# A two-layer transformer kernel: down products over 128 rows with zeroed rows, and two biases moved

## The diff under test

In the second part of each down product (expert and shared) all 128 rows are contracted in place of 64 or 48; GpSimd zeroes rows 64 to 127 of the four operands after each attention, layer 1's rest weights are padded from 48 to 64 rows in memory, and the shared product waits for the zeroing. V's bias is no longer added to V; it is added to y transposed where that is copied to `xT` (the softmax weights sum to one). VectorE waits for that bias before its first work. The output bias is written into PSUM banks 4 to 7 by four one-row matmuls of 512 columns, two ahead of the last transposes of the attention and two behind them, and the output product accumulates onto it. The broadcast loads of both biases go.

```diff
-            sp.dma_start(bias_qk[:, :, :], a["bqk"]).then_inc(S("bias_qkv"), 16)
-            row_of(bias_v, "bv", S("bias_qkv"))
+            sp.dma_start(bias_qkv[:, :, :], a["bqkv"]).then_inc(S("bias_qkv"), 16)
...
-                                row_of(bias_o, "bo", S("bias_o"))
+                                sp.dma_start(bias_o2[:, :, :], a["bo"].rearrange("(o a n) -> o a n", o=1, a=1)
+                                             .broadcast_to([1, 2, D])).then_inc(S("bias_o"), 16)
...
-                    sp.dma_start(w_rest[0:rest, r, :], a[f"dn{L}"][bass.ds(e, 1)].rearrange("o p n -> (o p) n"))\
+                    sp.dma_start(w_rest[0:HALF, r, :], a[f"dn{L}"][bass.ds(e, 1)].rearrange("o p n -> (o p) n"))\
...
                 ch.link(pool.memset(rows, 0.0))
+                f = SFULL[L]
+                pool.memset(acts[HALF:P, f * T:(f + 1) * T], 0.0).then_inc(S("zero_rest"), 1)
+                pool.memset(w_sdn[HALF:P, f, :], 0.0).then_inc(S("zero_rest"), 1)
+                pool.memset(eact[HALF:P, :, P:2 * P], 0.0).then_inc(S("zero_rest"), 1)
+                pool.memset(w_rest[HALF:P, :, :], 0.0).then_inc(S("zero_rest"), 1)
...
-                if L == 0:
-                    pe.wait_ge(S("bias_qkv"), 32)
...
-                                       start=(k == 0), stop=(k == KD - 1 and L == 1))
-                    if L == 0:
-                        mm = pe.matmul(dst, ones_row[:, :], bias_v[0:1, :], start=False, stop=True)
+                                       start=(k == 0), stop=(k == KD - 1))
...
+                def seed_output(bank):
+                    pe.matmul(ps[:, bank, :], ones_row[:, :], bias_o2[:, :, :], start=True, stop=False)
...
                 for x in SCHEDULE:
+                    if L == 0 and x == SCHEDULE[-1]:
+                        pe.wait_ge(S("exp0"), 2 * NSTEP * NG)
+                        pe.wait_ge(S("bias_o"), 48)
+                        seed_output(4)
+                        seed_output(5)
...
+                if L == 0:
+                    seed_output(6)
+                    seed_output(7)
                 units_out = (S(f"unit_out{L}"), EMPTIED[-1])
...
-                                       start=(k == 0), stop=(k == KD - 1 and L == 1))
-                    if L == 0:
-                        mm = pe.matmul(dst, ones_row[:, :], bias_o[0:1, :], start=False, stop=True)
+                                       start=(k == 0 and L == 1),
+                                       stop=(k == KD - 1 and (L == 1 or i % 2 == 1)))
...
+                pe.wait_ge(S("zero_rest"), 4 * (L + 1))
...
-                        rows_j = P if j < SFULL[L] else srest
-                        mm = pe.matmul(ps[:, 6 + i % 2, 0:D], actv[0:rows_j, j, i * P:(i + 1) * P],
-                                       w_sdn[0:rows_j, j, :], start=(j == 0), stop=(j == nsc - 1))
+                        mm = pe.matmul(ps[:, 6 + i % 2, 0:D], actv[:, j, i * P:(i + 1) * P], w_sdn[:, j, :],
+                                       start=(j == 0), stop=(j == nsc - 1))
...
-                    mm = pe.matmul(ps[:, 4 + r % 2, 0:D], eact[0:erest, r % 2, P:2 * P], w_rest[0:erest, w, :],
+                    mm = pe.matmul(ps[:, 4 + r % 2, 0:D], eact[:, r % 2, P:2 * P], w_rest[:, w, :],
...
+                        if tag == "y0":
+                            ins = nc.scalar.activation(xT[:, k, 0:CH], ps[:, k, :], ACT.Identity,
+                                                       bias=bias_qkv[:, 2, k:k + 1])
...
-                srest, erest = SHARED[L] - SFULL[L] * P, INTER[L] - P
+                srest, erest = SHARED[L] - SFULL[L] * P, HALF
...
+                    if tag == "y0":
+                        ins = v.tensor_scalar(xT[:, k, CH:T], ps[:, KD + k, :], bias_qkv[:, 2, k:k + 1], None, ALU.add)
...
             halves = (list(range(0, TPC)), list(range(TPC, NT)))
+            dve.wait_ge(S("bias_qkv"), 16)
             for L in range(2):
```

More of the change, by code:

```diff
@@ L271, in build @@
         w_o = sb("w_o", [P, KD, D])
-        bias_qk = sb("bias_qk", [P, 2, KD])
-        bias_v = sb("bias_v", [P, D])
-        bias_o = sb("bias_o", [P, D])
+        bias_qkv = sb("bias_qkv", [P, 3, KD])
+        bias_o2 = sb("bias_o2", [1, 2, D])
         cos_t = sb("cos_t", [P, T])
@@ L475, in _ @@
                     zero_outs()
-                rest = INTER[L] - P
                 def weights_in(r, e):
@@ L779, in _ @@
                 pe.wait_ge(S(f"exp{L}"), 2 * NSTEP * NG)
-                if L == 0:
-                    pe.wait_ge(S("bias_o"), 48)
                 for i in range(NT):
@@ L940, in xT_copy @@
                         act.wait_ge(S("turned"), NC * turned(tag) + k + 1)
-                        nc.scalar.activation(xT[:, k, 0:CH], ps[:, k, :], ACT.Copy).then_inc(S("xT_act"), 1)
+                        if tag == "y0":
+                            ins = nc.scalar.activation(xT[:, k, 0:CH], ps[:, k, :], ACT.Identity,
+                                                       bias=bias_qkv[:, 2, k:k + 1])
+                        else:
+                            ins = nc.scalar.activation(xT[:, k, 0:CH], ps[:, k, :], ACT.Copy)
+                        ins.then_inc(S("xT_act"), 1)
                 def norm(i, dst, src):
@@ L961, in _ @@
                 if L == 0:
-                    act.wait_ge(S("bias_qkv"), 32)
+                    act.wait_ge(S("bias_qkv"), 16)
                 def qk_out(m):
@@ L971, in qk_out @@
                             if L == 0:
-                                ins = nc.scalar.activation(dst, src, ACT.Identity, bias=bias_qk[:, j, m:m + 1])
+                                ins = nc.scalar.activation(dst, src, ACT.Identity, bias=bias_qkv[:, j, m:m + 1])
                             else:
@@ L1184, in xT_copy @@
                     dve.wait_ge(S("turned"), NC * turned(tag) + KD + k + 1)
-                    v.tensor_copy(xT[:, k, CH:T], ps[:, KD + k, :]).then_inc(S("xT_dve"), 1)
+                    if tag == "y0":
+                        ins = v.tensor_scalar(xT[:, k, CH:T], ps[:, KD + k, :], bias_qkv[:, 2, k:k + 1], None, ALU.add)
+                    else:
+                        ins = v.tensor_copy(xT[:, k, CH:T], ps[:, KD + k, :])
+                    ins.then_inc(S("xT_dve"), 1)
             halves = (list(range(0, TPC)), list(range(TPC, NT)))
+            dve.wait_ge(S("bias_qkv"), 16)
             for L in range(2):
@@ L1533 @@
     d["wo1"] = g["L1_attn_wo"].T
-    d["bqk"] = np.stack([by_four(g[f"L0_attn_{n}"].reshape(D)).reshape(KD, P) for n in ("bq", "bk")]).transpose(2, 0, 1)
-    d["bv"] = g["L0_attn_bv"].reshape(D)
+    d["bqkv"] = np.stack([f(g[f"L0_attn_{n}"].reshape(D)).reshape(KD, P)
+                          for n, f in (("bq", by_four), ("bk", by_four), ("bv", np.asarray))]).transpose(2, 0, 1)
     d["bo"] = g["L0_attn_bo"]
@@ L1559 @@
     d["dn0"] = down0[:, P:]
-    d["dn1"] = g["L1_ffn_w_down"][:, P:]
+    d["dn1"] = np.pad(g["L1_ffn_w_down"][:, P:], ((0, 0), (0, HALF - (INTER[1] - P)), (0, 0)))
     d["sgu0"] = up(g["L0_ffn_shared_gate_w"].T, g["L0_ffn_shared_up_w"].T)
```

## The computation

```
x = x + layernorm(attention0(layernorm(x)))   # q, k, v = x W + b;  y = softmax(q k^T / 4, causal) v;  y Wo + bo
x = x + layernorm(experts0(layernorm(x)))     # 4 of 32:  gate * (silu(x Wg) * (x Wu)) Wd,  + shared expert
x = x + layernorm(attention1(layernorm(x)))   # rotary, no biases
x = x + layernorm(experts1(layernorm(x)))     # RMS norm inside, 4 of 32, shared expert, inner residual
```

## Where the time went without the edit

| | |
|---|---|
| time, median of 3 (lowest to highest) | 946.65 us (946.18 to 947.49) |
| profiled execution: its own time, its span | 955.26 us, 953.4 us |
| busy: PE, PEld, DVE, ACT, POOL | 750.7, 442.3, 495.8, 342.5, 276.5 us |
| DMA moved | 109.00 MB, mean 114 GB/s |
| expert up products (L899): x1152 | 155.1 us busy, mean 288 ns |
| expert down products, 128 rows (L910): x192 | 63.1 us busy, mean 412 ns |
| expert down products, 64 or 48 rows (L912): x192 | 69.2 us busy, mean 441 ns |
| one-row bias matmuls of V (L693) and output (L790): x16 each | 5.6 us busy, mean 426 ns each |
| GpSimd's gather (L621) and scatter (L628): x96 each | mean 1024 and 1011 ns |
| transfer of the Q and K biases (L426), issue to landing | 6.7 us |

### One profiled run, no edit

One profiled execution on the slowest core, in us unless ns is written; L12 is line 12 of the kernel. 1 busy time (PEld: TensorE's weight loads), 2 busy tenths in 40 slices (PEclk: granted clock), 3 DMA queues, 4 the chain that ended last, 5 costly groups with the idle time before them and its releaser, 6 DMA issues. The chain is left out here.

```text
span 953.4 us, 14195 instructions
## 1 busy us (share of the span) xinstructions
PE 750.7 (79%) x4419; PEld 442.3 (46%) x4419; DVE 495.8 (52%) x1370; ACT 342.5 (36%) x726; POOL 276.5 (29%) x303
## 2 busy tenths in 40 slices
PE   4979999858797987978860668999982999988850
PEld 2533443336365766656640343344342647766630
DVE  3289776055633333433337668887517642433427
ACT  3524657712332222222221434566763310222211
POOL 2310111100165555555530054011210012455520
PEclk9999999985899899899985788999996799989985
DMA  2450111301346666665545054102003100556653
GB/s 85 137 173 29 42 29 60 118 1 45 105 149 214 202 208 203 216 208 198 163 134 183 1 155 132 36 4 92 1 1 112 31 7 17 160 197 214 216 170 126
DMA packets 63972, 109.00 MB, mean 114 GB/s; under 512 B 14952, under 2 KB 40704, under 8 KB 63792
## 3 DMA queue, kind: packets, MB, share of 16 engines
q1 hardware_dynamic: 54640, 94.25, 30.9%
q0 software_dynamic: 9216, 14.06, 4.6%
q10 hardware_dynamic: 64, 0.03, 0.0%
HBM read 84.89 MB, written 19.99 MB: 110 GB/s over the span
## 5 line engine op out<-in xcount | busy, mean ns | idle before, releaser
L1230 DVE TENSOR_REDUCE mx<-ps 128x1 f32<-128x512 f32 (+3 forms) x304 | 180.1, 655 | 52.6 <-PE ps L716 43.4
L1014 ACT ACTIVATE X<-ps 128x1024 f32<-128x1024 f32 (+1 forms) x192 | 146.1, 810 | 83.3 <-PE ps L742 82.7
L899 PE MATMUL ps<-X,KA 128*128 128x128 f32 x1152 | 155.1, 288 | 2.2 <-ACT X L1096 2.1
L899 PEld LDWEIGHTS ps<-X,KA 128*128 128x128 f32 x1152 | 146.1, 203 | 4.7 <-issue 3.7
L621 POOL DMA_INDIRECT KA<-token_rows,row_of_slot x96 | 98.3, 1024 | 163.6 <-DVE row_of_slot L1402 114.8
L628 POOL DMA_INDIRECT outs<-X,token x96 | 97.1, 1011 | 130.7 <-DVE mine L1448 76.0
L1462 DVE TENSOR_TENSOR X<-ps,X 128x128 f32<-128x128 f32 x96 | 27.9, 290 | 186.9 <-ACT X L1106 134.5
L713 PE MATMUL ps<-KA,QA 112*128 112x512 bf16 (+3 forms) x384 | 115.2, 349 | 12.2 <-DMA KA<-X 6.5
L608 POOL TENSOR_SCALAR_AFFINE_SELECT X<-X 128x512 f32<-128x512 f32 x64 | 40.6, 634 | 224.7 <-ACT X L1014 224.7
L742 PE MATMUL ps<-QA,KA 114*128 114x512 bf16 (+3 forms) x384 | 93.6, 330 | 4.0 <-ACT X L1014 3.7
L910 PE MATMUL ps<-KA,X 128*128 128x256 f32 x192 | 63.1, 412 | 39.9 <-DVE X L1465 36.4
(11 more groups left out here) (212 smaller groups left out, 880.9 us busy)
## 6 DMA issues: line engine op xcount, KB each, us to landing
KA<-in_ex SPq DMA_DIRECT2D x96, 512.0 KB
outs<-empty SPq DMA_DIRECT2D x4, 1024.0 KB, 7.6
KA<-in_dn SPq DMA_DIRECT2D x64, 64.0 KB
X<-outs SPq DMA_DIRECT2D x8, 512.0 KB, 6.0
V<-outs SPq DMA_DIRECT2D x8, 512.0 KB, 7.4
QA<-X SPq DMA_DIRECT2D x28, 128.0 KB, 2.5
KA<-X SPq DMA_DIRECT2D x28, 128.0 KB, 2.5
QA<-w_sdn SPq DMA_DIRECT2D x28, 128.0 KB, 2.5
```

Of the source, the lines that this page charges most:

```text
L899: mm = pe.matmul(ps[:, 2 + r % 2, m * P:(m + 1) * P], w_ex[:, w, col:col + P], rowsT[:, r % 2, k, :], start=(k == 0), stop=(k == KD - 1))
L1014: nc.scalar.activation(probs[:, st % PB, 2 * p:2 * p + 2, off:CH], ps[:, 4 + 2 * p:6 + 2 * p, off:CH], ACT.Exp, scale=SCALE).then_inc(S(f" ...
L1230: v.tensor_reduce(mx[:, part, i, h0:h0 + nh], ps[:, n % RB, 0:nh * w].rearrange("p (h w) -> p h w", h=nh), AX.X, ALU.max)\
```

## Timing with the edit

New time over old: 1.0057, so slower.

| | before | after |
|---|---|---|
| median of 42 runs each (lowest to highest) | 948.97 us (940.46 to 955.33) | 953.2 us (947.28 to 964.59) |
| ratio, 95% interval | | 1.0057 (1.004 to 1.0074) |
| profiled execution: its own time, its span | 955.26 us, 953.4 us | 945.97 us, 944.2 us |
| busy: PE, PEld, DVE, ACT, POOL | 750.7, 442.3, 495.8, 342.5, 276.5 us | 710.1, 462.4, 497.3, 342.5, 282.0 us |

The kernel became slower by 0.57%, about 5.4 us; 922 us were predicted. The profiled execution of before is among the slowest of its kernel and that of after is faster than all 42 runs of its own, so their spans are not compared, and a few us between them in a long stage can be scatter too.

What follows compares the result with a forecast made beforehand. The prediction took TensorE's own sequence to pace the expert loops, with GpSimd's transfers a floor just below. Its terms, -18 - 4 - 4 - 3 + 4.5, summed to about -25 us, giving 922 us, range 905 to 938.

Steps and rivals of the forecast that it cites:

- 18 us of gain: Two expert loops: what the forecast kept of 26 us over 96 tiles from the shorter down product.
- TensorE's own sequence sets the pace between stalls: Two expert loops: TensorE sets the pace, so four down passes at 0.88 us, not 1.15, save 0.27 us a tile.
- the discount behind it: Expert loops: GpSimd's floor of about 2.65 us a tile, sooner weights and ScalarE's stalls cut 26 us to 18.
- VectorE's early wait for the biases: Opening: VectorE's first statistics wait for biases landing at 9.1 us instead of starting at 4.38; costs 4.5 us.
- V's product: Attention: loses eight one-row bias matmuls, but next scores also wait for stored rows of Q and K; gain 3 us.
- The output product: Attention's output: eight one-row bias matmuls go, about 6 us off the path, less about 2 for seeds; gain 4 us.
- the 2 us allowed: Output product: the part of its about 6 us gain that the four wider bias seeds give back.
- GpSimd's zeroing: Zeroing of the down products' operand rows: falls into GpSimd's idle time, with no cost counted.
- The shared down product: Shared expert: 16 places where the second down pass gains as in the expert loops; gain 4 us.
- a pace set by GpSimd and the late start: Strongest counter-case: GpSimd, weights' landing or ScalarE paces the loops, only the late start counts; 950 us; slower 0.03.
- no change 0.04 and slower 0.03: Whole kernel: the chances given to an unchanged and a slower time, against 0.93 for faster.
- the shorter attention products: Attention, in the 950 us counter-case: the savings from bias matmuls removed there are absorbed and gain nothing.

## Looking back

### Why the prediction was wrong

The main cause: in the expert loops TensorE was not what set the pace; GpSimd's indirect transfers held it up, by way of signals that came late. The change made the down product shorter, as forecast (0.87 us in place of 1.15), and the loops did not get faster; with that part of the change alone the kernel took 964.51 us, 1.0074 (1.0037 to 1.011) of the kernel before, where the prediction counted 18 us of gain. With most of GpSimd's gathers left out of both kernels, the same shorter product was worth 27 us.

The step that failed is "TensorE's own sequence sets the pace between stalls", and the discount behind it: of 26 us worked out for 96 tiles, it took GpSimd's two indirect transfers a tile (1.02 us and 0.30 us each, 2.65 us a tile) to be a floor below the pace, which would cost only part of the gain. It reckoned with 3.2 us a tile on the mean and a loop of about 203 us in layer 0. Measured from the first tile's up product to the 64th's, that loop took 222 us over 63 steps, 3.5 us each, and the 0.7 us above TensorE's undisturbed 2.77 us were put down to stalls of their own kind. They were GpSimd's doing too: while it issued transfers back to back, TensorE's signals reached ScalarE and SyncE up to 5 us late, until GpSimd ran out of ready work. In the two profiles, before and after, 23 activations began more than 4 us late, each between 0.3 us ahead of and 1.3 us behind the end of the last transfer of such a row. With the shorter product ScalarE waited longer: its lateness, summed over the tiles, was 126 to 137 us in three profiled kernels with 64- and 48-row products and 157 to 182 us in three with 128-row ones. That this is because a faster TensorE hands GpSimd its work sooner is argued, not shown.

That GpSimd's transfers are the cause was shown by leaving out most of the row gathers, which halves them (one execution of each kernel). The lateness fell to 14 us in the changed kernel and 11 us in the kernel before, layer 0's loop fell from 224 to 158 us in the changed kernel and from 223 to 175 us in the kernel before, and the changed kernel was then 33 us faster than the kernel before (851.01 against 884.27 us). The loops were 27 us apart: 0.28 us a tile, and 0.27 had been worked out. So the size of the gain was right, and the stage could not use it. The weights' traffic alone does not make the signals late: without the gathers the DMA moved 252 GB/s in place of 196 in the changed kernel. Nor did late rows or weights set the pace: in the profile after, VectorE idled 3.5 us for gathered rows and TensorE's up products 1.4 us for weights, in all.

The other terms, point by point:

- VectorE's early wait for the biases: forecast 4.5 us, measured 6.0 us at the start (10.37 against 4.38 us), since the transfer, now of all three biases, took 8.0 us to land and not 6.7. With the wait moved to its use the kernel took 0.9964 (0.9922 to 1.0005) of the kernel before, against 1.0057 with it.
- V's product: forecast 3 us. It won back 5.5 of the 6.0 us (the score products for the first maxima start 0.5 us later than before) and would have won more but for 1.93 us of waiting for stored rows.
- The output product: forecast 4 us. From 0.5 us behind at the attention's last product, the changed kernel was 2.4 us ahead at the statistics: 2.9 us. The product fell from about 13.5 to 7.1 us, and the four seeds with the transposes after them took 3.7 us back (8.1 us in place of 4.4 from the attention's last product to the output product), more than the 2 us allowed. Of this, 1.4 us is the last transposes, 3.37 us in place of 1.97, at a granted clock of 0.50 (1.2 GHz) in place of 1.00; with the wait for the biases moved, where the clock stayed at 1.00 there, the way from the attention's last product to the output product took 6.7 us, 2.3 more than before. GpSimd's zeroing was not quite free: one step of VectorE's statistics beside it took 0.95 us in place of 0.17.
- The shared down product: forecast 4 us. From its first pass to the first expert product it took 11.6 us before and 8.7 us after in layer 0, 25.5 and 22.5 us in layer 1: 5.9 us.

With the loops' product put back and the wait moved, these gains stood alone: 0.9914 (0.9875 to 0.9953), about 8 us. 7 us lost in the loops, 6 us at the start and 8 us gained make 5 us slower, and 5.4 us were measured, but the sum is not that tight: each timed part is uncertain by some 4 us. By the rows of the stages the gain outside the loops is 13 us with the wait moved (4.5 up to the first maxima, 2.9 and 5.9), not 8; and moving the wait was worth 9 and 10 us in two pairs of kernels that differ in it alone, where those rows show 5.0 (45.74 to 40.71 us). The signs are shown; what each part is worth within a few us is not.

The prediction named the way in which it failed, a pace set by GpSimd and the late start, with 950 us, and gave no change 0.04 and slower 0.03. That 950 us lies near the measured 953.2 us is in part luck: the loops lost some 7 us where it had them keep their pace, and the shorter attention products gained where it had them absorbed. The row against the forecast was in the profile before: TensorE idle 36.4 us ahead of the first down product, ended by VectorE, behind it ScalarE, behind that an up product that had long ended (at 301.16 us in one tile, whose activation began at 306.29). A wait that ends long after its releaser has ended has another cause, and the chance belonged there.

What stays open is how GpSimd's transfers delay another engine's signals. The gathers' packets and GpSimd's work of issuing them went away together, so no run tells these two apart; and that the 7 us come from the longer lateness rests on the lateness being longer in the three profiles with 128 rows, not on a run that changed it alone. The loops of these six profiles took 325 to 343 us with 64 and 48 rows and 326 to 342 us with 128: they show that the gain is missing, and leave the size of the loss to the timed runs.

### What to carry to other kernels

Before counting what a faster instruction saves in a loop, look for the engine whose queue runs with no gaps but its own, and for waits that end microseconds after their releaser did; take that engine's load away in a trial, and see whether the loop falls to the pace of the engine you mean to speed up. Where the loop is paced by indirect transfers on GpSimd, fewer of them a tile come first, and the TensorE gain is there to be had afterwards (27 us here, in kernels that leave out most gathers and so do not compute the experts' sums). A wait placed at the top of an engine's program counts from the first instruction on: put it where its data are used.

### What the runs showed of the hardware

A matmul of fewer rows between 128-row ones costs TensorE's overlap on both sides: in the kernel before TensorE's weight loads idled 0.33 us ahead of the 64-row passes and again behind them, and the four down passes took 1.15 us, 0.87 us with 128 rows throughout. Without most gathers, the two kernels' loops put the cost at 0.28 us a tile. The Trainium skill's page "TensorEngine Tiling (Array Packing)", section "Key Properties", says that a change of the tiling mode drains TensorE; whether a product of 64 or 48 rows is such a change, no run here shows.

TensorE's semaphore updates arrived up to 5 us late, several within a quarter of a microsecond, while GpSimd issued indirect transfers with gaps of 0.30 us, in both layers' loops. Where GpSimd had one transfer a tile, the activation began about 0.12 us after the product's end. The Trainium skill's page "DMA: Bandwidth & Descriptors", section "SWDGE vs HWDGE vs iDMA", says that GpSimd's software builds the descriptors of such transfers; the trace agrees in that each holds GpSimd for about 1.02 us.

TensorE's granted clock fell to 0.50 (1.2 GHz), for 3.4 to 6.8 us, during or right behind the four one-row seeds of 512 columns in three of the five profiled kernels that have them (in the changed kernel from 191.17 to 194.58 us), and stayed at 1.00 in this stretch in the three kernels without them. What decides it, no run here shows.
